# Row transposes moved from TensorE to the DMA queue, and three shells cut in two

**Profiler page.** The page is one execution under the profiler, slowest core; times in us unless marked ns, Lnnn a source line. Parts: engine busy times, 40 slices in busy tenths (PEclk is TensorE's granted clock), DMA queues, the critical chain, the costliest instruction groups (busy, mean ns, idle before and its releaser), DMA issues.

```text
span 410.0 us, 6991 instructions
## 1 busy us (share of the span) xinstructions
PE 393.7 (96%) x2592; PEld 213.5 (52%) x2592; DVE 168.9 (41%) x579; ACT 128.8 (31%) x304; POOL 108.1 (26%) x120
## 2 busy tenths in 40 slices
PE   4888999999999999999999999999999999999996
PEld 4766776545544444444444444444444444444475
DVE  1679999954047102640057004710264005700002
ACT  1578988635303111131104110311104110411121
POOL 0312332644214310451044100441045103420020
PEclk9999999999999999999999999999999999999999
DMA  8999958901500140011201140014001120010001
GB/s 240 343 339 333 341 158 184 175 7 48 159 0 27 51 130 0 26 53 55 75 0 36 42 128 0 26 51 128 0 26 51 55 74 0 29 49 26 27 27 51
DMA packets 62697, 36.59 MB, mean 89 GB/s; under 512 B 12240, under 2 KB 60880, under 8 KB 62672
## 3 DMA queue, kind: packets, MB, share of 16 engines
q1 hardware_dynamic: 62672, 36.25, 31.7%
HBM read 25.23 MB, written 8.39 MB: 82 GB/s over the span
## 4 chain that ended last, share of the span: by engine, by line
PE 68%; DVE 19%; POOL 6%; issue 3%; ACT 2%; DMA 1%; SPq 0%; POOLq 0%; DVEq 0%; ACTq 0%
PE acc L1237 18%; PE acc L1239 18%; PE acc L1238 18%; DVE stage L903 7%; DVE stats L891 5%; POOL rstd L515 4%; PE tp L1207 3%; PE acc L1346 3%; DVE mv L896 2%; PE tp L1244 2%; PE tp L1220 2%; DVE stage L557 2%; PE tp L1246 1%; PE tp L1245 1%; DMA mat<-in_adj_dram 1%
## 5 line engine op out<-in xcount | busy, mean ns | idle before, releaser
L1237 PE MATMUL acc<-mat,g 128*128 128x512 f16 x496 | 188.0, 379 | 0.5 <-DVE g L640 0.5
L1239 PE MATMUL acc<-mat,g 128*128 128x512 f16 x496 | 188.0, 379 | 0.0
L1238 PE MATMUL acc<-mat,g 128*128 128x512 f16 x496 | 188.0, 379 | 0.0
L692 DVE SCALAR_TENSOR_TENSOR stage<-stage,acc 128x512 f16<-128x512 f16 x31 | 21.2, 685 | 184.6 <-ACT stage L1024 184.6
L1239 PEld LDWEIGHTS acc<-mat,g 128*128 128x128 f16 x496 | 48.5, 98 | 58.5
L1237 PEld LDWEIGHTS acc<-mat,g 128*128 128x128 f16 x496 | 48.5, 98 | 52.2 <-DVE g L640 0.8
L1238 PEld LDWEIGHTS acc<-mat,g 128*128 128x128 f16 x496 | 48.5, 98 | 51.2
L1149 ACT ACTIVATE stage<-tp,y_out 128x128 f32<-128x128 f32 x124 | 35.3, 368 | 87.3 <-PE tp L1246 84.7
L1024 ACT ACTIVATE stage<-acc 128x512 f16<-128x512 f32 x31 | 18.6, 599 | 80.9 <-PE acc L1239 80.9
L507 POOL TENSOR_TENSOR stage<-stage 128x512 f32<-128x512 f32 x15 | 21.9, 1458 | 51.4 <-ACT stage L1149 51.4
L1167 ACT ACTIVATE g<-stage 128x1024 f16<-128x1024 f32 x12 | 12.8, 1069 | 71.8 <-DVE stage L903 71.8
(11 more groups left out here) (82 smaller groups left out, 368.7 us busy)
## 6 DMA issues: line engine op xcount, KB each, us to landing
out_dram<-stage SPq DMA_DIRECT2D x31, 256.0 KB, 2.3
stage<-in_x_dram SPq DMA_DIRECT2D x8, 512.0 KB, 4.8
mat<-in_adj_dram SPq DMA_DIRECT2D x13, 256.0 KB, 7.2
x<-in_x_dram SPq DMA_DIRECT2D x6, 512.0 KB, 5.0
mat<-in_adj_dram SPq DMA_DIRECT2D x11, 192.0 KB, 7.0
stage<-in_adj_dram SPq DMA_DIRECT2D x3, 512.0 KB, 5.8
x<-in_x_dram SPq DMA_DIRECT2D x4, 256.0 KB, 6.4
stage<-in_adj_dram SPq DMA_DIRECT2D x1, 960.0 KB, 7.6
```

The costliest lines, as they stand in the source:

```text
L692: nc.vector.scalar_tensor_tensor(out=u16[:, j % 2, 1], in0=u16[:, j % 2, 0], scalar=U_DOWN, in1=acc[:, j, :], op0=ALU.mult, op1=ALU.subtra ...
L1237: nc.tensor.matmul(acc[:, j, :], g[:, par, m, 0, :], blocks(m, a, b, 0), start=(m == 0), stop=False)
L1238: nc.tensor.matmul(acc[:, j, :], g[:, par, m, 1, :], blocks(m, a, b, 0), start=False, stop=False)
L1239: return nc.tensor.matmul(acc[:, j, :], g[:, par, m, 2, :], blocks(m, a, b, 1), start=False, stop=(m == NB - 1))
```

**Starting point.**

| | before |
|---|---|
| time, median of 3 runs (lowest to highest) | 411.06 us (410.8 to 411.25) |
| the profiled execution's own time | 411.77 us |
| its span in the profile | 410.0 us |
| PE, DVE, ACT, POOL busy | 393.7, 168.9, 128.8, 108.1 us |
| granted TensorE clock, mean | 1.0 of full speed |
| chain that ended last, by engine | PE 68%, DVE 19%, POOL 6%, issue 3%, ACT 2%, DMA 1% |
| PE's waits for DMA and other engines in the first 130 us | 6.0 us for the first `adj` column, then seven of 0.2 to 1.2 us |

**Computes.**

```python
N = 2048; B = 8; F = 128
h = relu((x - mean(x)) / sqrt(var(x) + 1e-5))        # over F, x: (8, 2048, 128)
A = relu((adj + adj.T) * 0.5)                        # adj: (2048, 2048)
D = A.sum(axis=1)
d = where(D > 0, D ** -0.5, 0)
L = eye(N) - d[:, None] * A * d[None, :]
out = x + relu(einsum('nm,bmo->bno', L, einsum('bnf,fo->bno', h, W)))
```

**Change tried.** Rows 9 to 15, not 11 to 15, get their first blocks by DMA transposes: rows 9 to 11 eight blocks, rows 12 to 15 eleven. A row's transposes wait for as many shells' low halves, and the load of the second batch's x stands behind those of rows 9 and 10. TensorE's mirrors and ScalarE's copies fall from 80 blocks to 52. Shells 0 to 2 pass relu, high and low half in two pieces. The x of the first batch comes in five groups, the first of one block. The second batch's normalization moves from VectorE to ScalarE. The orders of TensorE, VectorE, ScalarE and GpSimd are written anew, and the identity matmuls fall from 88 to 68, of which 32 stand ahead of the first transpose. The diff is cut to its core; the orders of VectorE, ScalarE and GpSimd are left out.

```diff
@@ -40,7 +40,10 @@
     BPC = CW // P
     NCH = N // CW
     RING, DIAG, BANKS, QT, NSLOT = 79, 3, 4, 4, 4
-    EARLY, DM, QD = NB // 2, 11, 8
+    EARLY, DM = NB // 2, 9
+    BY_DMA = [8, 8, 8, 11, 11, 11, 11]
+    SPLIT = 3
+    LN_GROUPS = [(0, 1), (1, 3), (4, 4), (8, 4), (12, 4)]
     HALF = NB // 2
     HCW = CW // 2
     LAST = B * NCH - 1
@@ -72,7 +75,7 @@
 
     def mirrors_of(k):
 
-        top = DM if k < QD else NB
+        top = next((j for j in range(max(k + 1, DM), NB) if BY_DMA[j - DM] > k), NB)
         return [(j, min(BPC, top - j)) for j in range(k + 1, top, BPC)]
 
     f_before = [sum(len(mirrors_of(s)) for s in range(k)) for k in range(NB + 1)]
...
@@ -238,15 +244,15 @@
             return 2 if k + 1 < NB else 1
 
         PE_ORDER = (
-            "T0.0 W12 T0.1 W12 T0.2 W12 T0.3 W10 T0.4 T1.0 W14 T1.1 W28 C0 T1.2 T1.3 P0.0 P0.1 P0.2 "
-            "P0.3 M0.0 T2.0 T2.1 M0.1 M0.2 T2.2 T2.3 M1.0 C1 M1.1 M1.2 P1.0 T3.0 P1.1 T3.1 T3.2 P1.2 "
-            "T3.3 P1.3 T4.0 C2 T4.1 M2.0 T4.2 P2.0 P2.1 P2.2 M2.1 P2.3 T5.0 M3.0 M3.1 C3 T5.1 T5.2 C4 "
-            "M4.0 M4.1 T6.0 P3.0 P3.1 P3.2 T6.1 P3.3 T6.2 P4.0 P4.1 P4.2 T7.0 C5 T7.1 P4.3 T7.2 P5.0 "
-            "P5.1 M5.0 T8.0 T8.1 P5.2 C6 P5.3 T9.0 P6.0 T9.1 M5.1 P6.1 P6.2 C7 T10.0 M6.0 T10.1 P6.3 C8 "
-            "P7.0 T11.0 P7.1 T11.1 P7.2 M7.0 P7.3 C9 T12.0 T13.0 P8.0 P8.1 T14.0 C10 C11 P8.2 M8.0 P8.3 "
-            "C12 M8.1 P9.0 T15.0 P9.1 C13 P9.2 C14 M9.0 M9.1 P9.3 M10.0 P10.0 M10.1 P10.1 P10.2 P10.3 "
-            "P11.0 M11.0 P11.1 P11.2 P11.3 P12.0 P12.1 M12.0 P12.2 P12.3 P13.0 P13.1 M13.0 P13.2 P13.3 "
-            "P14.0 M14.0 P14.1 P14.2 P14.3 P15.0 P15.1 P15.2 P15.3 "
+            "W32 T0.0 W6 T0.1 W12 T0.2 T0.3 T0.4 W6 M0.0 T1.0 W6 T1.1 W6 P0.0 P0.1 T1.2 T1.3 P0.2 P0.3 "
+            "C0 T2.0 T2.1 M0.1 T2.2 P1.0 P1.1 T2.3 P1.2 P1.3 C1 M1.0 M1.1 T3.0 T3.1 T3.2 M2.0 T3.3 P2.0 "
+            "P2.1 P2.2 T4.0 C2 T4.1 T4.2 P2.3 M2.1 T5.0 C3 T5.1 T5.2 P3.0 P3.1 P3.2 P3.3 T6.0 M3.0 M3.1 "
+            "M4.0 C4 T6.1 T6.2 M5.0 C5 P4.0 T7.0 P4.1 P4.2 T7.1 T7.2 P4.3 P5.0 P5.1 P5.2 T8.0 P5.3 T8.1 "
+            "C6 P6.0 T9.0 P6.1 T9.1 M6.0 P6.2 P6.3 M7.0 C7 T10.0 P7.0 P7.1 T10.1 C8 P7.2 T11.0 P7.3 "
+            "T11.1 P8.0 M8.0 P8.1 C9 P8.2 P8.3 T12.0 P9.0 M9.0 P9.1 P9.2 C10 P9.3 C11 T13.0 T14.0 P10.0 "
+            "P10.1 T15.0 C12 M10.0 M11.0 P10.2 C13 P10.3 M12.0 P11.0 P11.1 C14 P11.2 M13.0 P11.3 P12.0 "
+            "P12.1 P12.2 P12.3 M14.0 P13.0 P13.1 P13.2 P13.3 P14.0 P14.1 P14.2 P14.3 P15.0 P15.1 P15.2 "
+            "P15.3 "
         ).split()
         steps = [(u[0], *(int(n) for n in u[1:].split("."))) for u in PE_ORDER]
 
...
@@ -291,15 +297,17 @@
                              ).then_inc(here, 16)
 
             def load_x0(q):
-                ts = slice(q * BPC, (q + 1) * BPC)
+                first, n = LN_GROUPS[q]
+                ts = slice(first, first + n)
                 sp.dma_start(x0[:, ts, :], x_blocks[0, :, ts, :]).then_inc(x0_here[q], 16)
 
             def mirror_late_row(j):
 
-                sp.wait_ge(lo_done, QD)
+                n = BY_DMA[j - DM]
+                sp.wait_ge(lo_done, n)
                 for h in range(2):
-                    sp.dma_start_transpose(mat[:, 0:QD, h, j * P:(j + 1) * P],
-                                           mat[:, j, h, 0:QD * P]).then_inc(late_row_here[j - DM], 16)
+                    sp.dma_start_transpose(mat[:, 0:n, h, j * P:(j + 1) * P],
+                                           mat[:, j, h, 0:n * P]).then_inc(late_row_here[j - DM], 16)
...
@@ -350,14 +359,21 @@
                     sp.dma_start(xs[par][:, ts, :], x_blocks[b, :, ts, :]).then_inc(x_here[par], 16)
 
 
-            row, col = last_in(X1, NB)
-            sp.wait_ge(lo_done, row + 1)
-            sp.wait_ge(diag_done, row + 1)
-            if col >= 0:
-                sp.wait_ge(adjT_ready, t_before[col + 1])
-            load_x(1, 1)
+            def load_x1():
+
+                row, col = last_in(X1, NB)
+                sp.wait_ge(lo_done, row + 1)
+                sp.wait_ge(diag_done, row + 1)
+                if col >= 0:
+                    sp.wait_ge(adjT_ready, t_before[col + 1])
+                load_x(1, 1)
+
             for j in range(DM, NB):
+                if j == DM + 2:
+                    load_x1()
                 mirror_late_row(j)
+            if DM + 2 >= NB:
+                load_x1()
 
             def store(b, j, par):
                 sp.wait_ge(add_done, NCH * b + j + 1)
...
@@ -655,27 +678,18 @@
                     i = nc.vector.bn_aggr(mv[:, t, :], stats[:, t, :])
                 i.then_inc(mv_done, 1)
 
-            def normalize_1(q):
+            def shifts_1():
 
                 dve.wait_ge(gain_done, 1)
-                if q == 0:
-                    row, col = last_in(NORM, NB)
-                    dve.wait_ge(lo_done, row + 1)
-                    dve.wait_ge(diag_done, row + 1)
-                    if col >= 0:
-                        dve.wait_ge(adjT_ready, t_before[col + 1])
-                for t in range(q * BPC, (q + 1) * BPC):
-                    i = nc.vector.tensor_scalar(norm[:, t, :], xs[1][:, t, :], mv[:, t, 0:1],
-                                                gain[:, t:t + 1], ALU.subtract, ALU.mult)
-                i.then_inc(norm_done, 1)
+                nc.vector.scalar_tensor_tensor(out=shift1[:, :], in0=mv[:, :, 0], scalar=-1.0, in1=gain[:, :],
+                                               op0=ALU.mult, op1=ALU.mult).then_inc(shift1_done, 1)
 
             def g_lo1(q):
 
                 dve.wait_ge(ghi_done, q + 1)
                 ts = slice(q * BPC, (q + 1) * BPC)
-                nc.vector.scalar_tensor_tensor(out=g[:, 1, ts, 1, :], in0=norm[:, ts, :], scalar=0.0,
-                                               in1=g[:, 1, ts, 0, :], op0=ALU.max, op1=ALU.subtract
-                                               ).then_inc(glo_done, 1)
+                nc.vector.tensor_tensor(g[:, 1, ts, 1, :], norm[:, ts, :], g[:, 1, ts, 0, :], ALU.subtract
+                                        ).then_inc(glo_done, 1)
 
             dve.wait_ge(ident_done, 1)
             nc.vector.tensor_copy(ident16[:, :], ident[:, :]).then_inc(ident16_done, 1)
...
@@ -952,18 +967,26 @@
 
         @block.scalar
         def _(act):
+            def relu_part(k, first, last, groups, total, done):
+
+                act.wait_ge(sum_done, t_before[k] + groups)
+                r = row_part(k, first, last - first)
+                nc.scalar.activation(r, r, ACT.Relu, scale=0.5 * LO_UP, accum_out=total).then_inc(done, 1)
+
+            def relu_first(k):
+                relu_part(k, k, k + HALF, 2, rowacc[:, k:k + 1], relu_part_done)
+
+            def relu_middle_of_0():
+                relu_part(0, HALF, NB - 1, 4, secondacc[:, 0:1], relu_part_done)
+
+            def relu_end_of_0():
+                relu_part(0, NB - 1, NB, 5, lastacc[:, :], relu_done)
+
+            def relu_rest(k):
+                relu_part(k, k + HALF, NB, len(blocks_of(k)), secondacc[:, k:k + 1], relu_done)
+
             def relu(k):
-
-                act.wait_ge(sum_done, t_before[k + 1])
-                r = row_part(k, k, NB - k)
-                nc.scalar.activation(r, r, ACT.Relu, scale=0.5 * LO_UP, accum_out=rowacc[:, k:k + 1]
-                                     ).then_inc(relu_done, 1)
-
-            def relu_of_shell_0(first, last, groups, total, done):
-
-                act.wait_ge(sum_done, groups)
-                r = row_part(0, first, last - first)
-                nc.scalar.activation(r, r, ACT.Relu, scale=0.5 * LO_UP, accum_out=total).then_inc(done, 1)
+                relu_part(k, k, NB, len(blocks_of(k)), rowacc[:, k:k + 1], relu_done)
 
...
+            def normalize_1(q):
+
+                act.wait_ge(shift1_done, 1)
+                if q == 0:
+                    row, col = last_in(NORM, NB)
+                    act.wait_ge(lo_done, row + 1)
+                    act.wait_ge(diag_done, row + 1)
+                    if col >= 0:
+                        act.wait_ge(adjT_ready, t_before[col + 1])
+                for t in range(q * BPC, (q + 1) * BPC):
+                    i = nc.scalar.activation(norm[:, t, :], xs[1][:, t, :], ACT.Relu, scale=gain[:, t:t + 1],
+                                             bias=shift1[:, t:t + 1])
+                i.then_inc(norm_done, 1)
+
             def g_hi1(q):
...
@@ -1209,9 +1248,9 @@
 
             def mat_transposes(k, i, j, n):
 
-                if k == 0 and i == 0:
-                    pe.wait_ge(lo_first_done, 1)
-                elif i == 0 or k == 0:
+                if k < SPLIT and j + n <= k + HALF:
+                    pe.wait_ge(lo_part_done, k + 1)
+                else:
                     pe.wait_ge(lo_done, k + 1)
                 bank_free(pe, "M", k, i)
                 for h in range(2):
...
@@ -1283,19 +1322,19 @@
                 else:
                     j = i[0]
                     if j == 0:
```

(319 more changed lines are left out.)

94 lines of the change are left out of this document (37 added, 57 removed).

**After the run.** Change in run time: +0.26%.

The changed kernel takes 411.97 us (median of 14 runs, 411.4 to 413.49), the kernel before 411.21 us (14 runs, 410.58 to 411.97). The ratio is 1.0026, 95% interval 1.0018 to 1.0034: slower, by 0.8 us between the medians and 1.1 us by that ratio, where 2.5 us of gain were forecast (411.06 to 408.6). The profiled executions took 411.76 us (after) and 411.77 us (before), with spans of 410.0 us each. So the execution of before whose trace stands above was 0.6 us over its kernel's median, and the two traces show why nothing was won rather than the whole 1.1 us.

A forecast was written before the change was run, and what follows sets the result against it. TensorE was taken as full from about 50 us, the DMA transposes as bounding the first batch: last landing 86.8 plus 2.6 us of products gives 89.4 instead of 91.6, gain 2.2; likeliest 408.6 us, range 405.0 to 411.6.

The forecast's parts named there:

- TensorE alone would end 4 to 6 us sooner: TensorE up to the first batch's end: 56 fewer transposes save 3.1 us, plus some regained idle; about half expected lost waiting.
- idle time that the earlier start would win back: TensorE between 20 and 30 us: of 2.0 us idle, split shells and the early x group should win back some.
- The stream of transposes: DMA transposes of 136 blocks, 27.4 us plus 2.04 for the x load: start 55.5, issue ends 84.9, last lands 86.8 us.
- the wait foretold for row 14: Late first batch: TensorE was expected to wait for rows 14 and 15, losing there about half of its gain.
- Whatever ends the first batch sooner shortens the whole run by that much: TensorE from about 50 us to the end: taken as full, so an earlier first-batch end shortens the run equally.
- The strongest way to a slower run: DMA transposes start no earlier than 58.5 us, blocks cost a tenth more: row 15 lands at 92.5, time 414.5 us.
- the sum's 2.2 us: First batch's end: last landing at 86.8 plus row 15's products, 2.6 us, gives 89.4 instead of 91.6, a gain of 2.2.

**Why the prediction was wrong.**

**The main cause.** TensorE lost the high clock during the build, and the forecast had no term for it. In the trace of the changed kernel it idles 1.68 and 0.95 us between 36.6 and 40.8 us, the granted clock reads 0.62 from 40 to 44 us, nine matmuls take 3.62 us from start to start instead of 1.94, and the products up to the second batch take 43.41 us instead of 41.42. These 2.0 us, and 0.49 us more for the `adj` transposes, stand against 2.96 us won by moving mirrored blocks to DMA. All 14 runs had a mean clock between 0.987 and 0.996; the kernel before had 0.999 or 1.0 in 23 of 25. With the gaps filled by matmuls that compute nothing the same kernel runs at clock 1.0 in eight runs of ten and takes 410.04 us instead of 411.97, now faster than before (ratio 0.9977, 0.9965 to 0.9988). And the kernel before, deprived of its identity matmuls, takes 410.6 us in the four runs whose mean clock is 1.0 and 413.3 us in the six where it is lower. So 1.9 of the 3.4 us between forecast and result are shown to be the gaps and their clock; the rest is taken up below.

**The step that failed: "TensorE alone would end 4 to 6 us sooner".** It added 3.1 us of transposes to idle time that the earlier start would win back. The first term was right, 2.96 us by the trace. The second was not: idle and filler together went from 17.43 to 17.27 us. The first product did start 4.1 us sooner (16.52 instead of 20.60), but the lead ran out on the way. Only shells 1 and 2 were newly cut, for shell 0 was in pieces before, and the first whole shells lost it again: the low half of shell 3 came 1.5 us sooner (38.25 instead of 39.78) and that of shell 4 0.4 us later (43.51 instead of 43.12). The first two lines are from before, the last two from after:

```profile
38.03 1.75 DVE L612 SCALAR_TENSOR_TENSOR mat<-mat,stage 128x1536 f16<-128x1536 f16 x1
41.50 1.62 DVE L612 SCALAR_TENSOR_TENSOR mat<-mat,stage 128x1408 f16<-128x1408 f16 x1
...
36.50 1.75 DVE L635 SCALAR_TENSOR_TENSOR mat<-mat,stage 128x1536 f16<-128x1536 f16 x1
41.89 1.62 DVE L635 SCALAR_TENSOR_TENSOR mat<-mat,stage 128x1408 f16<-128x1408 f16 x1
```

So TensorE gave most of its lead back as idle before 41 us. With the gaps filled shell 4's low half is no sooner (43.62 us), so this part is not the clock's. And the sum took every row at the full rate, because the column of the granted clock reads 1.00 throughout in the trace of before. That kernel's 88 identity matmuls, which I counted only as work to be dropped, help to keep it there: without them the mean clock fell in six runs of ten.

**The stream of transposes: it started late, and it is no limit of its own.** The forecast took the end of the first batch from the stream of DMA transposes: begin at 55.5 us, last landing at 86.8, then row 15's four products. It began at 59.19, because shell 7's low half ended 1.3 us later than before instead of sooner; its first transpose to its last issue took 26.7 us where 29.4 were reckoned (27.4 and the x load's 2.0), and the last one landed 2.7 us after that instead of 1.9, so row 15's products started at 88.63. They waited 0.61 us for the stream, as foretold in kind; the wait foretold for row 14 did not come. But the stream follows TensorE. With all gaps filled it starts 1.56 us sooner, at 57.63 us (55.5 was too early even at full clock), and row 15's products start at 86.49 without a wait for it in the profile; its last landing, near 86.4 us, leaves little room all the same. And shortening it does not pay: with eight blocks by DMA for every row, not eleven for the last four, the wait goes and the kernel gets 1.5 us slower (413.47 instead of 411.97 us), and 1.3 us slower with gaps filled too (411.88 instead of 410.57 us), with the 12 blocks back on TensorE and ScalarE.

**"Whatever ends the first batch sooner shortens the whole run by that much"** did not hold either. In the changed kernel the second batch begins 0.42 us sooner, and a wait for ScalarE near 98 us, which now normalizes the second batch and copies results out of PSUM late, costs TensorE 0.47 us; the spans of the two traces are equal. With all gaps filled 2.2 us are won at the start of the second batch and 1.6 us in the span (408.4 instead of 410.0 us).

**The strongest way to a slower run** was named as a stream that starts no earlier than 58.5 us and costs a tenth more for each block, with a time of 414.5 us. It did start later than that, but took less for each block, and the run was slower by another way.

**What came out at full clock, and how much of it was luck.** With all gaps filled the second batch begins at 89.44 us; 89.4 was reckoned. The size agrees by errors that cancel: the stream starts 2.1 us later than reckoned, takes 26.3 us instead of 29.4, lands 2.4 us after its last issue instead of 1.9, and the second batch then waits 0.20 us for VectorE, which the sum did not have. Of the 2.2 us, 0.71 us from start to start (0.55 us of it idle) are lost again near 97 us, where ScalarE copies results out late. This was read from the trace; with the same filling and eight blocks for every row, moving the normalization back to VectorE in another order won nothing (412.34 us against 411.88), so its price is open. So is how much of the remaining 1.4 us between 410.04 and the 408.6 forecast is the choice of the trace: the profiled execution of before was 0.6 us over its median, and the forecast of 408.6 took 0.3 us more than the sum's 2.2 us from 411.06.

**What to carry to other kernels.**

Where a trace shows matmuls that feed nothing, ask what clock the engine would have without them before counting them as work to save. When a change gives TensorE a lead over the engines that feed it, as here, the lead can turn into gaps in the middle of the kernel, whose price is the idle time plus the half-rate work that follows. Compare the same instruction's start-to-start time before and after (0.216 against 0.43 us here), not only busy shares. A zero matrix times the identity, added to an open accumulation, filled such gaps here without a bank of its own.

**What was not expected of the hardware.**

- The same program at the same order had a mean clock of 0.987 to 0.996 in 14 executions, and 1.0, 0.996 or 0.995 in ten of another; one trace shows one of these cases, so several runs' clocks have to be read.
- The column of the granted clock can miss a spell, and it misses the first one of each kernel. In the kernel before without its identity matmuls it reads 1.00 from 10 to 20 us and 0.99 from 20 to 30, while the timeline shows the products at the half rate from 18.68 to 22.92 us:

```profile
10.00:20.00 10.00, 6.86 (x54) 4.61 (x53) 8.20 (x24) 5.05 (x11) 3.12 (x4) 1.00 1.10 346
20.00:30.00 10.00, 8.56 (x92) 5.71 (x91) 6.15 (x15) 7.21 (x11) 2.30 (x2) 0.99 1.12 341
...
19.08 0.63 PE L1238 MATMUL acc<-mat,g 128*128 128x512 f16 x1
19.51 0.63 PE L1239 MATMUL acc<-mat,g 128*128 128x512 f16 x1
...
22.92 0.38 PE L1238 MATMUL acc<-mat,g 128*128 128x512 f16 x1
23.13 0.38 PE L1239 MATMUL acc<-mat,g 128*128 128x512 f16 x1
```

  The kernel before reads 1.00 from its start, but its identity matmuls show the half rate at first, twelve in 1.49 us, and the full one later, fourteen in 0.94 us:

```profile
9.04 1.49 PE L1269 MATMUL acc<-ident 128*128 128x128 f16 x12
...
14.41 0.94 PE L1269 MATMUL acc<-ident 128*128 128x128 f16 x14
```

  So a mean clock of 1.0 in these runs says nothing of their first microseconds.

- The length of the stream of transposes grows less than their width. The ten behind the x load took 15.90 to 18.09 us with 80 blocks (five traces) and 19.09 to 19.86 us with 104 (three traces).
